# Panel matmuls moved behind the matmul that sums over rows, and Euler units dealt out anew over the columns with three and two tiles

**Profiler page.** The page is one execution under the profiler, slowest core; times in us unless marked ns, Lnnn a source line. Parts: engine busy times, 40 slices in busy tenths (PEclk is TensorE's granted clock), DMA queues, the critical chain, the costliest instruction groups (busy, mean ns, idle before and its releaser), DMA issues.

```text
span 3727.8 us, 78929 instructions
## 1 busy us (share of the span) xinstructions
PE 2579.4 (69%) x21764; PEld 1972.6 (53%) x21793; DVE 2663.5 (71%) x15199; ACT 1116.3 (30%) x5033; POOL 1409.1 (38%) x6517
## 2 busy tenths in 40 slices
PE   7888988888989998888888888841133242140098
PEld 6776877677767776665666666631133121110043
DVE  5555556666666666666666888888899989999914
ACT  2333333344444444444443444420010010000013
POOL 5467445556566656666665444410000000000000
PEclk8799779998998989998999999975566565565599
DMA  2000000000000000000000000000000000000001
GB/s 64 2 2 2 2 2 2 2 2 2 2 2 2 2 2 2 2 2 1 2 2 7 1 2 1 2 33 0 1 0 1 0 0 0 0 0 0 0 1 45
DMA packets 14650, 18.48 MB, mean 5 GB/s; under 512 B 1664, under 2 KB 11008, under 8 KB 13952
## 3 DMA queue, kind: packets, MB, share of 16 engines
q1 hardware_dynamic: 14208, 13.42, 1.2%
HBM read 9.22 MB, written 4.19 MB: 4 GB/s over the span
## 4 chain that ended last, share of the span: by engine, by line
PE 50%; DVE 40%; issue 5%; ACT 3%; POOL 2%; DVEq 0%; DMA 0%; POOLq 0%; ACTq 0%
PE ps L775 8%; PE ps L760 8%; PE ps L731 5%; DVE h L2264 4%; PE ps L751 4%; PE ps L682 4%; PE ps L704 3%; PE ps L696 3%; PE ps L845 3%; DVE ps L1690 2%; PE ps L833 2%; PE ps L1047 2%; DVE small L1679 1%; ACT small L1389 1%; DVE small L1684 1%
## 5 line engine op out<-in xcount | busy, mean ns | idle before, releaser
L760 PEld LDWEIGHTS ps<-cw,big 128*128 128x128 bf16 x11088 | 509.0, 106 | 13.5 <-POOL cw L1158 9.2
L760 PE MATMUL ps<-cw,big 128*128 128x63 bf16 x11088 | 504.4, 204 | 12.3 <-POOL cw L1158 8.3
L775 PEld LDWEIGHTS ps<-UR 128*128 128x128 f32 x2552 | 365.4, 209 | 199.4 <-DVE UR L1770 149.4
L1684 DVE RECIPROCAL small<-small 128x1 f32<-128x1 f32 x511 | 83.8, 164 | 472.3 <-ACT small L1389 469.0
L775 PE MATMUL ps<-UR 128*128 128x128 f32 (+8 forms) x2552 | 381.3, 284 | 25.8 <-DVE UR L1770 13.2
L751 PE MATMUL ps<-UR,ident 128*128 128x126 f32 (+2 forms) x1020 | 251.8, 330 | 108.0 <-DVE UR L1692 107.9
L1162 POOL TENSOR_SCALAR small<-small 128x1 f32<-128x1 f32 x511 | 117.3, 229 | 494.6 <-ACT small L1391 490.1
L845 PEld LDWEIGHTS ps<-small 128*128 128x128 f32 x766 | 123.6, 200 | 283.7 <-issue 218.6
L731 PE MATMUL ps<-ident 128*128 128x256 f32 x892 | 258.6, 404 | 0.0
L751 PEld LDWEIGHTS ps<-UR,ident 128*128 128x128 f32 x1020 | 163.1, 201 | 146.3 <-DVE UR L1692 146.2
L845 PE MATMUL ps<-small 128*128 128x2 f32 x766 | 141.7, 255 | 133.0 <-DVE am L1755 128.2
(11 more groups left out here) (623 smaller groups left out, 7437.3 us busy)
## 6 DMA issues: line engine op xcount, KB each, us to landing
out<-xs SPq DMA_DIRECT2D x16, 256.0 KB, 2.3
m<-in_adj SPq DMA_DIRECT2D x1, 1024.0 KB, 5.4
before<-c_before SPq DMA_DIRECT2D x1, 1024.0 KB, 5.2
notafter<-c_notafter SPq DMA_DIRECT2D x1, 1024.0 KB, 8.2
sib<-c_sib SPq DMA_DIRECT2D x1, 448.0 KB, 3.5
own<-c_own SPq DMA_DIRECT2D x1, 384.0 KB, 3.2
big<-c_iota SPq DMA_DIRECT2D x1, 256.0 KB, 3.6
h<-c_lanes SPq DMA_DIRECT2D x1, 186.0 KB, 3.3
```

The lines of the kernel that those rows point to most:

```text
L760: last = nc.tensor.matmul(ps[3][:, PIECES + 64 * m:PIECES + 64 * m + 3 * repeats].rearrange("p (r c) -> p r c", c=3), parts[current[k]][:, ...
L775: last = nc.tensor.matmul(ps[2][:, 0:width], over(x_of(j)), flat[:, j, 2 * first:2 * first + width], start=(j == tp), stop=(j == T - 1))
L1684: return h_.mark(nc.vector.reciprocal(RB0, S0))
```

**Old kernel.**

| what | value |
|---|---|
| median of 3 runs | 3722.01 (3714.46 to 3728.78) |
| the profiled execution's own time | 3729.55 |
| its span | 3727.8 |
| TensorE matmul busy | 2579.4 (69%) |
| VectorE busy | 2663.5 (71%) |
| ScalarE busy | 1116.3 (30%) |
| GpSimd busy | 1409.1 (38%) |
| mean granted TensorE clock | 0.823 of full |
| chain that ended last, by engine | TensorE 50%, VectorE 40% |
| sum over rows (L845), first and last start | 32.9 and 2021.3 |

**Computes.**

```python
def euler_step(h, _):                       # layer 0, 8 times, B=16, N=512, D=128
    ax = jnp.einsum('nm,bmd->bnd', adj_mx, h)
    f = alph * 0.5 * (ax - h) + h @ w_eff - h + x0
    return (h + dt * f, None)
...
deg = jnp.sum(A, axis=0) + jnp.sum(A, axis=1) - jnp.diagonal(A)
L = jnp.diag(deg) - A                       # layer 1, A = adj, 512 x 512
L_norm = d_inv_sqrt[:, None] * L * d_inv_sqrt[None, :]
_, U = jnp.linalg.eigh(L_norm)
agg = jnp.einsum('mn,bnd->bmd', U.T, features)
h = jax.nn.relu(agg @ W1 + b1)
out = h @ W2 + b2
return jnp.einsum('nm,bmd->bnd', U, out)
...
x = _layernorm(x + layer0(x, adj))
x = _layernorm(x + layer1(x, adj))
```

**Patch.** For columns with three or two tiles the panel's matmuls, which stood ahead of the wait for the sum over rows, are issued behind it. With four tiles and with one they stay. The units are dealt out anew:

| columns | units before (place 1, place 2) | units after |
|---|---|---|
| three tiles, sum column | 0, 1 | 1, 0 |
| three tiles, other panel column (steps 0, 1, 5, 6, 7) | 0, 1 | 1, 1 |
| two tiles, sum column | 1, 1 | 1, 0 |
| all others | as they were | as they were |

```diff
-            wanted = (0, 0, 0) if n_on == 1 else (0, 0, 1) if n_on == 4 or n_on == 3 and panel else (0, 1, 1)
+            sums = panel and 2 <= panel[1] < 2 + panel[4]
+            wanted = (0, 0, 0) if n_on == 1 else (0, 0, 1) if n_on == 4 else (0, 1, 0) if sums else (0, 1, 1)
...
+            def panel_products(k, adds_done):
+
+                stage = panel_stage(k)
+                if not stage:
+                    return 0
...
                 for _ in range(euler_units(k)[1]):
                     next(state, None)
                 keep_clock(k, 1)
-                stage = panel_stage(k)
-                if stage:
-                    kb, step, index, t0, n0 = stage
...
-                        adds_done += 1
+                if n_on in (1, T):
+                    adds_done += panel_products(k, adds_done)
                 if final:
                     break
                 if n_on > 1:
                     pe.wait_ge(rq_ready, k + 1)
                     pe.wait_ge(y_ready, k + 1)
                     nc.tensor.matmul(ps[3][:, 8:10], over(RQ), CY, start=True, stop=True).then_inc(cy_ready, 1)
+                    if n_on < T:
+                        panel_products(k, adds_done)
                 else:
```

More of the change, by code:

```diff
@@ L734, in _ @@
             counted = {"stores": 0, "closed": 0}
+            def panel_products(k, adds_done):
+                stage = panel_stage(k)
+                if not stage:
+                    return 0
+                if stage:
+                    kb, step, index, t0, n0 = stage
+                    cols = slice(t0 * P, N)
+                    old, new = parts[index % 2], parts[(index + 1) % 2]
+                    if step == 0:
+                        if adds_done:
+                            pe.wait_ge(panel_added, adds_done)
+                        pe.wait_ge(r_ready, k)
+                        if copied_before[kb]:
+                            pe.wait_ge(panel_copied, copied_before[kb])
+                        for j in range(t0, T):
+                            last = nc.tensor.transpose(ps[5][0:2 * PANEL, j * P:(j + 1) * P],
+                                                       flat[:, j, 2 * (kb - PANEL):2 * kb], ident[:, 0:P])
+                        last.then_inc(panel_ready, 1)
+                    if step == 1:
+                        pe.wait_ge(panel_copied, copied_number[kb, "rows", 0])
+                        nc.tensor.matmul(ps[5][0:2 * PANEL, cols], swap[:, :], panel_rows[0][:, cols],
+                                         start=True, stop=True).then_inc(panel_ready, 1)
+                    if n0 > 1:
+                        if 0 <= step - 2 < n0:
+                            i = step - 2
+                            pe.wait_ge(panel_copied, copied_number[kb, "rows", 1])
+                            if i > 2:
+                                pe.wait_ge(panel_rest, rest_number[kb, "third", i - 3])
+                            for q in range(PARTS):
+                                nc.tensor.matmul(banks[i % 3][:, cols], ident16, old[:, q, t0 + i, cols],
+                                                 start=(q == 0), stop=False)
+                            nc.tensor.matmul(banks[i % 3][:, cols], panel_rows[0][:, (t0 + i) * P:(t0 + i + 1) * P],
+                                             panel_rows[1][:, cols], start=False, stop=True).then_inc(panel_ready, 1)
+                    elif step == 2:
+                        pe.wait_ge(panel_copied, copied_number[kb, "rows", 1])
+                        nc.tensor.matmul(ps[5][:, cols], panel_rows[0][:, cols], panel_rows[1][:, cols],
+                                         start=True, stop=True).then_inc(panel_ready, 1)
+                        return 1
+                return 0
```

**Estimate beforehand.** The prediction took TensorE's work and VectorE's path to y as alternating limits with three and two tiles. Its terms, 8 - 18 - 6 - 5 = -21, gave 3701 us; it put the likeliest case at 3697, range 3666 to 3724.

**Outcome.** The edit saved 0.8% of the run time.

| what | before | after |
|---|---|---|
| median, 4 runs each | 3723.94 (3714.46 to 3728.78) | 3693.85 (3691.57 to 3698.36) |
| ratio after to before | | 0.992, 95% interval 0.9903 to 0.9937 |
| span of the profiled execution | 3727.8 | 3696.6 |

A forecast was written before the change was run, and what follows sets the result against it.

The forecast's parts named there:

- The clock: Three-tile panels: filling the idle time saves about half of some 35 us lost to clock dips: -18 us.
- this case: Three-tile panels: the clock dips may go wholly at most panels, which moved the forecast from 3701 to 3697 us.
- Free units in steps 5 to 7: Three tiles: a unit of about 1.0 us fits in TensorE's 1.86 us idle time; 24 units for nothing.
- the strongest rival: Steps 5 to 7: dips stay, a 2.06 us unit outlasts the wait; about 3738 us; slower by over 0.5%: 0.08.
- Sum columns with three tiles: Three-tile sum columns: TensorE is never idle, so the new order leaves about 4.77 us per column: no gain.
- Steps 0 and 1: Three-tile panels: no room for a unit, so about +0.35 and +0.65 us, together +8 us over eight panels.
- Two tiles: Two-tile part: shorter sum columns, about -6 us, and units running out earlier, -5 us.
- the first term: Two-tile sum columns: 4.6 us instead of 5.06 without their second unit, about -6 us over 16 columns.
- The second: Units run out some 12 columns earlier; those columns hold filler of about 1.6 us instead of 2.0: -5 us.

**Why the prediction was right in its total, and two of its steps weren't.**

The three-tile stretch holds the columns in which three of the four tiles are still at work. Its columns are named by their step, their place in a group of 16: steps 0 to 7 carry the panel and its splitting, and the sum columns, in which the panel forms a row of tiles, are steps 2 to 4. Units are small pieces of the Euler work. Place 1 for a unit lies ahead of the sum over rows, which waits for y from VectorE; place 2 lies behind it, and then the dots open the next column.

The forecast was 3697 us, and 3694 was measured, with a gain of 0.8%. The cause it named held: **in the panels of the three-tile stretch a second Euler unit fills TensorE's wait for VectorE, and so TensorE's clock stays at 2.4 GHz in nearly all of them.** The number that shows it: the kernel before, with nothing but about 1 us of unused matmuls put into that wait in steps 5 to 7 of each three-tile panel, took 3690.5 us beside 3714.8 (ratio 0.9935, 0.9911 to 0.9959), its three-tile stretch went from 626.2 to 596.2 us, and the granted clock there from 0.92 to 0.99. Taken from the other side, the whole change without its second unit in those steps took 3731.7 beside the same 3714.8 (ratio 1.0037, 1.0014 to 1.0059), with its three-tile stretch at a clock of 0.92. Some of that loss, 14 us in the trace, lies in the two-tile stretch and is not explained.

- **The clock.** It was said that half of some 35 us lost behind the dips would come back: 18. Steps 5 to 8 of the eight panels became 29 us shorter. The mechanism was right and the term was too small. In windows of 12 us the kernel before shows a dip at each of the eight panels, and the kernel after shows one in the whole stretch (0.96 and 0.76 in two neighbouring windows from 1359 to 1383 us). The forecast had named this case and allowed it only 4 us more. The page "TensorE: Matmul & The Clock Gate" of the Trainium skill (section "HAM oscillation — how this bites in real kernels") describes a kernel whose TensorE falls to the half clock behind each of its waits for data; the traces here show the same pattern, but behind shorter waits than the 3 to 5 us for DMA there: a wait of 1.86 us for VectorE in a column of 5.63 us, and a clock of 0.50 behind it. By the same page's rule (section "Terms"), the penalty is the time at the half clock times one half; as an estimate from it, a clock of 0.92 over 626.2 us is some 100 us at the half clock and costs 50 us, of which going to 0.99 would bring back 44. The filled wait brought 30, and the measurement decides. In the two slow columns behind that wait TensorE still waited 1.25 and 0.78 us for VectorE, so a part of the slow work probably ran in time that would have been waited anyway.
- **Free units in steps 5 to 7.** Right that a unit fits: the wait ahead of the sum over rows went from 1.86 to 1.16 us at the same step of a panel, and steps 5, 6 and 7 became 0.5, 1.4 and 1.4 us shorter. So the strongest rival, a unit at the half clock that outlasts the wait, didn't come. But no gain shows from the 40 units more that were done by then (last point): the kernel with unused matmuls in their place gained as much.
- **Sum columns with three tiles: "the change trades order, not work, so it stays about 4.77".** This step failed. From the starts of the sums over rows, steps 2, 3 and 4 went from 4.93, 4.96 and 5.35 us to 4.93, 5.47 and 5.87: +8 us over eight panels. The claim was read from the sum column of step 3, where y is ready early. In step 4 VectorE also splits a row of tiles ahead of y (0.57 us), so that y comes 3.65 us behind the start of the dots; a unit of 1.0 ahead of the sum then leaves 0.70 idle, and the panel's 1.4 us behind it make the next dots wait longer than the 1.0 of a unit would. The order did matter: with the units dealt out anew for steps 0, 1 and 5 to 7 but the sum columns and the panel's matmuls left as before, steps 3 and 4 took 4.95 and 5.35 us, and the stretch 602.8 instead of 608.9. With the panel's matmuls moved and the units dealt out as before the kernel took 3793 us (ratio 1.0179): place 1 is then empty in the panel's columns, the dips come earlier, and the stretch takes 687 at a clock of 0.85.
- **Steps 0 and 1: +8 us.** They grew by 0.20 and 0.39 us, 4.7 in all; mis-sized a little. The +0.35 and +0.65 didn't follow from their own rows either: a unit of 1.0 against idle time of 0.53 and nothing gives 0.47 and 1.0.
- **Two tiles: -6 and -5.** The two-tile part alone gave a ratio of 0.9985 (0.9971 to 0.9999), about 6 us. That is the size of the first term (whose own figures, 5.06 less 4.6 over 16 columns, give 7), though the interval reaches from 0.4 to 11. The second, that units run out sooner and the filler behind them is cheaper, has nothing behind it: units end with column 361 instead of 374, but outside the panels a column with units and one with filler both take about 4.03 us between dips, in both traces. So something else than TensorE's load sets that length, perhaps the wait of 0.39 us for VectorE that stands ahead of each pivot row there; that was not tried.

By terms the forecast was +8 -18 -6 -5 = -21, moved to -25. Measured it is +13 in steps 0 to 4, -29 in steps 5 to 8 and about -6 with two tiles: -22, and the timed difference is 30 (24 to 36 by the interval). The rest, 8 us, stays unassigned; the +13 and the -29 come from single traces, and the unchanged four-tile stretch alone differs by 5.5 us between these two and by up to 12.7 over all seven. So the total came out close partly because two errors, a clock term too small and a sum-column term left out, went against each other.

**What to carry to other kernels.**

Look at the granted clock of every stretch before asking which engine is the limit. Where TensorE falls to its half clock behind a recurring short wait, ready matmuls of another job, or even unused ones, put into that wait can shorten the work that follows. When work is moved behind a wait, count what is then left ahead of it, in every kind of step: here the place ahead of the wait was worth more to the longer of two jobs, since the dots followed directly behind the second place.

**What the runs showed of the hardware that was not expected.**

- About 1.0 us of matmuls per column, in three of sixteen columns, kept the clock of a 600 us stretch at 0.99 instead of 0.92. Work without any use made the kernel 0.65% faster.
- The wait ahead of the sum over rows did not by itself tell whether the clock would fall to 1.2 GHz. With the change but without the second unit in steps 5 to 7 it held behind a wait of 1.86 us and fell behind the next, of 1.88, in columns of 5.6 to 5.9 us. In the kernel before it fell behind a wait of 1.86 with one of 0.76 right behind it, and in the same panel with the unused matmuls behind 0.96 and 0.76. After the change it held in that panel behind 1.16 with 0.26 and 1.19 with 0.59.
- With the panel's matmuls moved and the units as before, where TensorE waits 0.85 to 0.90 us in each of the columns of steps 0 to 3 of one panel, the clock fell in steps 1 and 3 of that panel already (a unit of 2.07 and one of 1.94 us where 1.1 is usual), behind waits only half as long.
- The fall lasts longer than the wait: in the kernel before, the two columns behind the wait of 1.86 us took 6.96 and 6.68 us from dots to dots, although TensorE's waits in them were shorter, 1.25 and 0.78:

```profile
1153.91 1.16 PE L775 MATMUL ps<-UR 128*128 128x128 f32 x6 [0.76 <-DVE UR L1770]
...
1158.61 0.56 PE L845 MATMUL ps<-small 128*128 128x2 f32 x2 [1.25 <-DVE am L1755]
...
1165.29 0.56 PE L845 MATMUL ps<-small 128*128 128x2 f32 x2 [0.78 <-DVE am L1755]
```
